# Writing out the first rounds of the last stage of a gated attention and feed-forward layer, with an order of its own for each engine

### What is the reference?

```python
x = x + tanh(g_xattn) * attention(layernorm(x), ctx)        # 16 heads of 32, 2048 rows, 4096 keys
#   attention: q, k, v and the probabilities rounded to 8 bit steps, then @ Wp + bp
x = x + tanh(g_ffn) * ffn(layernorm(x))

def bitlinear158(x, w, b):
    xq = act_quant(rms_norm(x))        # 127 / largest |x| of a row, rounded
    wq = weight_quant(w)               # -1, 0, 1 times one scale
    return einsum('bsd,od->bso', xq, wq) + b

def ffn(x):
    h = silu(bitlinear158(x, w1, b1))          # 512 -> 2048
    h = gelu(h)
    h = layer_norm(h, ln_g, ln_b)
    return bitlinear158(h, w2, b2)             # 2048 -> 512
```

### Which lines change?

The first three rounds of the last stage are taken out of the loops, and on TensorE, ScalarE, GpSimd and VectorE each gets a written order. On TensorE, tile 2 is turned between the turns of tiles 0 and 1, project(2) comes ahead of first_product(0) and project(3) ahead of first_product(1); in round 2, project(4) and project(5) come ahead of first_product(3), and sum_weights stands behind that. On ScalarE, `keep_ints(0)` stands behind the last exponentials, and gelu(0), with both centre(2) and centre(3) around it, stands between silu(0) and silu(1). On GpSimd, scale_out(2) and scale_out(3) move into the loop of attention, and from then on invert_dev is done for one tile at a time. `project(2)` gets a wait for the last scaled scores, because its bank is one of the scores'. The mathematics is the same, and so are all tiles and their sizes.

```diff
@@ -1119,6 +1119,8 @@
                 pe.wait_ge(wp_ready, CT)
             pe.wait_ge(out_kept, i + 1)
             after(pe, x_ready, i)
+            if i == 2:
+                pe.wait_ge(scaled_ready, UNITS * NCH)
         for k in range(first, stop):
             last = pe.matmul(mixed_bank(i), outT[:, k, :], wp[:, k, :], start=(k == 0), stop=(k == CT - 1))
         if stop == CT:
@@ -1205,24 +1207,41 @@
 
     pe.wait_ge(fin_const, 2)
     weigh(UNITS - 5)
-    for i in pair_of(0):
-        turn_ints(i)
-
-    for r in range(1, PAIRS + 3):
+    weigh(UNITS - 4)
+    turn_ints(0)
+    turn_out(2)
+    turn_ints(1)
+
+    project(2)
+    turn_out(3)
+    first_product(0)
+    weigh(UNITS - 3)
+    project(3)
+    weigh(UNITS - 2)
+    first_product(1)
+    weigh(UNITS - 1)
+    turn_ints(2)
+    turn_out(4)
+    turn_ints(3)
+
+    first_product(2)
+    project(4)
+    turn_out(5)
+    project(5)
+    first_product(3)
+    sum_weights()
+    turn_ints(4)
+    turn_ints(5)
+
+    for r in range(3, PAIRS + 3):
         mixed, fed, done = pair_of(r), pair_of(r - 1), pair_of(r - 3)
         for i in range(2):
             if mixed:
                 turn_out(mixed[i])
-            if r == 1:
-                weigh(UNITS - 4 + 2 * i)
             if fed:
                 first_product(fed[i])
             if mixed:
                 project(mixed[i])
-            if r == 1:
-                weigh(UNITS - 3 + 2 * i)
-        if r == 2:
-            sum_weights()
         for i in done:
             second_product(i)
         for i in mixed:
@@ -1299,8 +1318,8 @@
         act.wait_ge(y_ready, i + 1)
         if i % 2:
             act.wait_ge(y_sq_ready, i)
-        elif i == 2 * LAST:
-            act.wait_ge(dev_ready, QT)
+        else:
+            act.wait_ge(dev_ready, i + 2)
         act.activation(squares, rows[i % ROW_BUFS], ACT.Square, accum_out=y_sq[:, i:i + 1]).then_inc(y_sq_ready, 1)
 
     def centre(i):
@@ -1336,21 +1355,64 @@
             centre(0)
         if g == 254:
             centre(1)
-        if g == UNITS - 1:
-            keep_ints(0)
         exponentials(g)
 
+    keep_ints(0)
+    keep_out(2)
     keep_ints(1)
-    for r in range(1, PAIRS + 3):
+
+    keep_heads(UNITS - 4)
+    keep_out(3)
+    silu(0)
+    keep_heads(UNITS - 3)
+    centre(2)
+    gelu(0)
+    centre(3)
+    keep_heads(UNITS - 2)
+    deviate(0)
+    silu(1)
+    keep_heads(UNITS - 1)
+    keep_ints(2)
+    keep_out(4)
+    keep_ints(3)
+
+    gelu(1)
+    deviate(1)
+    square(0)
+    keep_out(5)
+    silu(2)
+    centre(4)
+    square(1)
+    centre(5)
+    silu(3)
+    gelu(2)
+    keep_ints(4)
+    keep_ints(5)
+
+    keep_out(6)
+    gelu(3)
+    deviate(2)
+    deviate(3)
+    silu(4)
+    square(2)
+    keep_out(7)
+    centre(6)
+    silu(5)
+    square(3)
+    gelu(4)
+    centre(7)
+    gelu(5)
+    deviate(4)
+    deviate(5)
+    keep_ints(6)
+    keep_ints(7)
+
+    for r in range(4, PAIRS + 3):
         mixed, fed, normed = pair_of(r), pair_of(r - 1), pair_of(r - 2)
-        if r == 1:
-            keep_heads(UNITS - 4)
         if mixed:
             keep_out(mixed[0])
         if fed:
             silu(fed[0])
-        if r == 1:
-            keep_heads(UNITS - 3)
         for i in normed:
             square(i)
         if mixed:
...
@@ -1448,16 +1506,10 @@
         pool.wait_ge(gelu_ready, i + 1)
         pool.tensor_tensor(mean_neg[:, i:i + 1], h_sum[:, i:i + 1], inv_n[:, :], ALU.mult).then_inc(mean_ready, 1)
 
-    def invert_dev(r):
-        pool.wait_ge(dev_ready, 2 * r + 2)
-        pool.tensor_scalar(both(dev_mean, r), both(dev, r), 1.0 / INNER, EPS, ALU.mult, ALU.add).then_inc(dev_mean_ready, 1)
-        pool.wait_ge(dev_mean_ready, r + 1)
-        pool.tensor_tensor(both(rstd_2, r), both(dev_mean, r), power[:, :], ALU.pow).then_inc(rstd_2_ready, 1)
-
-    def invert_dev_alone(i):
+    def invert_dev(i):
         pool.wait_ge(dev_ready, i + 1)
         pool.tensor_scalar(dev_mean[:, i:i + 1], dev[:, i:i + 1], 1.0 / INNER, EPS, ALU.mult, ALU.add).then_inc(dev_mean_ready, 1)
-        pool.wait_ge(dev_mean_ready, i - LAST + 1)
+        pool.wait_ge(dev_mean_ready, i + 1)
         pool.tensor_tensor(rstd_2[:, i:i + 1], dev_mean[:, i:i + 1], power[:, 0:1], ALU.pow).then_inc(rstd_2_ready, 1)
 
     def invert_rms(r):
@@ -1488,25 +1540,72 @@
             scale_out(1)
         if g == 249:
             negate_mean(0)
+        if g == 252:
+            scale_out(2)
         if g == 253:
             negate_mean(1)
             invert_sd(0)
+        if g == 254:
+            scale_out(3)
     lowest(UNITS - 1)
     unpack_half(UNITS - 3, 0)
     split_inverse(0)
-    scale_out(2)
     unpack_half(UNITS - 3, 1)
     unpack(UNITS - 2)
-    scale_out(3)
     unpack(UNITS - 1)
 
-    for r in range(1, PAIRS + 2):
+    negate_mean(2)
+    scale_out(4)
+    mean(0)
+    negate_mean(3)
+    invert_sd(1)
+    split_inverse(1)
+    invert_dev(0)
+    scale_out(5)
+    pool.wait_ge(pv_ready, UNITS)
+    pool.memset(sum_parts, 0.0).then_inc(fin_const, 1)
+    mean(1)
+    invert_dev(1)
+
+    negate_mean(4)
+    scale_out(6)
+    negate_mean(5)
+    invert_sd(2)
+    split_inverse(2)
+    invert_rms(0)
+    scale_out(7)
+    mean(2)
+    pool.wait_ge(b2_loaded, 16)
+    pool.tensor_scalar(b2, b2, gate_tanh[:, 1:2], 0.0, ALU.mult, ALU.add).then_inc(gated_ready, 1)
+    pool.wait_ge(gated_ready, 1)
+    for i in range(4):
+        add_bias_2(i)
+    mean(3)
+    invert_dev(2)
+    invert_dev(3)
+
+    negate_mean(6)
+    scale_out(8)
+    pool.wait_ge(y_ready, 4)
+    add_bias_2(4)
+    add_bias_2(5)
+    mean(4)
+    negate_mean(7)
+    invert_sd(3)
+    split_inverse(3)
+    mean(5)
+    invert_rms(1)
+    scale_out(9)
+    invert_dev(4)
+    invert_dev(5)
+
+    for r in range(4, PAIRS + 2):
         mixed, fed, normed = pair_of(r), pair_of(r - 1), pair_of(r - 2)
         if mixed:
             negate_mean(mixed[0])
             if r + 1 < PAIRS:
                 scale_out(2 * r + 2)
-        if r >= 3 and fed:
+        if fed:
             pool.wait_ge(y_ready, 2 * r - 2)
             for i in fed:
                 add_bias_2(i)
...
@@ -1584,7 +1675,7 @@
 
     def scale_row(i):
         row = rows[i % ROW_BUFS]
-        dve.wait_ge(rstd_2_ready, i // 2 + 1 if i < 2 * LAST else i - LAST + 1)
+        dve.wait_ge(rstd_2_ready, i + 1)
         dve.wait_ge(u_ready, i + 1)
         dve.scalar_tensor_tensor(row, row, rstd_2[:, i:i + 1], ln_b, ALU.mult, ALU.add).then_inc(y_ready, 1)
 
@@ -1671,11 +1762,61 @@
     for i in pair_of(0):
         quantise_first(i)
     invert_steps(EARLY_TILES, QT)
-    for r in range(1, LAST + 2):
+
+    add_mixed(2)
+    add_mixed(3)
+    largest(2)
+    largest(3)
+    step_first(1)
+    quantise_first(2)
+    quantise_first(3)
+
+    dve.wait_ge(norm_loaded, 32)
+    centre_row(0)
+    scale_row(0)
+    largest_2(0)
+    add_mixed(4)
+    centre_row(1)
+    scale_row(1)
+    add_mixed(5)
+    largest(4)
+    largest(5)
+    step_first(2)
+    quantise_first(4)
+    quantise_first(5)
+    largest_2(1)
+    step_second(0)
+    quantise_second(0)
+    quantise_second(1)
+    dve.wait_ge(fin_const, 3)
+    dve.wait_ge(sums_ready, 1)
+    dve.tensor_copy(sum_hi, ps_o[0:P // 2, :]).then_inc(sum_math, 1)
+    dve.wait_ge(sum_math, 1)
+    dve.tensor_copy(sum_parts[0:1, :], sum_hi[0:1, :]).then_inc(sum_math, 1)
+    dve.tensor_tensor(sum_parts[D:D + 1, :], ps_o[D:D + 1, :], sum_hi[D:D + 1, :], ALU.subtract).then_inc(sum_math, 1)
+
+    centre_row(2)
+    scale_row(2)
+    add_mixed(6)
+    centre_row(3)
+    scale_row(3)
+    largest_2(2)
+    add_mixed(7)
+    largest(6)
+    largest(7)
+    step_first(3)
+    quantise_first(6)
+    quantise_first(7)
+    result(0)
+    largest_2(3)
+    step_second(1)
+    quantise_second(2)
+    quantise_second(3)
+    result(1)
+
+    for r in range(4, LAST + 2):
         mixed, normed, done = pair_of(r), pair_of(r - 2), pair_of(r - 3)
         for i in normed:
-            if i == 0:
-                dve.wait_ge(norm_loaded, 32)
             normalise(i)
         if mixed:
             add_mixed(mixed[0])
...
```

More of the change, by code:

```diff
@@ L1360, in _ @@
                         silu(fed[1])
-                    if r == 1:
-                        keep_heads(UNITS - 2)
                     if r - 1 == LAST:
@@ L1369, in _ @@
                             gelu(i)
-                        if r == 1:
-                            keep_heads(UNITS - 1)
                         if fed:
@@ L1520, in _ @@
                         if r - 1 == LAST:
-                            invert_dev_alone(i)
+                            invert_dev(i)
                     if mixed:
@@ L1527, in _ @@
                         split_inverse(r)
[L1528 to L1538, removed]
+                    if r - 1 != LAST:
+                        for i in fed:
+                            invert_dev(i)
             @block.vector
@@ L1699, in _ @@
                         result(done[1])
```

### What did one profiled run look like?

One profiled execution on the slowest core, in us unless ns is written; L12 is line 12 of the kernel. 1 busy time (PEld: TensorE's weight loads), 2 busy tenths in 40 slices (PEclk: granted clock), 3 DMA queues, 4 the chain that ended last, 5 costly groups with the idle time before them and its releaser, 6 DMA issues.

```text
span 1772.9 us, 34641 instructions
## 1 busy us (share of the span) xinstructions
PE 1536.8 (87%) x13207; PEld 752.9 (42%) x13207; DVE 1627.5 (92%) x2210; ACT 1395.8 (79%) x1352; POOL 1298.5 (73%) x1301
## 2 busy tenths in 40 slices
PE   7989968898898989888889888888888887789996
PEld 3544423444444444444444444444444443333332
DVE  6969878999999999999999989999999999488887
ACT  4568878888898888889888788887888787677874
POOL 1147646898989988988998888898898898453322
PEclk9989977999999999999999999999999999799998
DMA  7568857899958999986798998688898877214233
GB/s 243 192 228 295 283 182 151 168 176 176 164 110 148 179 170 177 178 153 122 143 182 169 173 169 153 113 144 161 144 162 140 152 132 145 71 36 95 52 74 83
DMA packets 721031, 274.22 MB, mean 155 GB/s; under 512 B 675609, under 2 KB 680281, under 8 KB 719586
## 3 DMA queue, kind: packets, MB, share of 16 engines
q1 hardware_dynamic: 719058, 268.81, 74.0%
q10 hardware_dynamic: 1104, 1.57, 0.3%
q0 software_dynamic: 704, 1.62, 0.2%
HBM read 68.21 MB, written 35.95 MB: 59 GB/s over the span
## 4 chain that ended last, share of the span: by engine, by line
DVE 34%; POOL 22%; PE 14%; issue 12%; ACT 2%; DMA 1%; POOLq 0%; SPq 0%; DVEq 0%; ACTq 0%
DVE att_scaled L1665 32%; POOL att_probsT L1397 18%; PE att_scores L1183 4%; PE att_ps_o L1203 3%; PE att_scores L1123 2%; POOL att_low_row L1387 2%; PE att_scores L1143 2%; POOL att_bias_row L1390 1%; PE att_scores L1184 1%; ACT att_pairs L1263 1%; DMA att_pairsT<-att_pairs 1%; DVE att_v_largest L1634 1%; PE att_scores L1085 1%; PE att_ps_v L1113 0%; PE att_ps_v L1203 0%
## 5 line engine op out<-in xcount | busy, mean ns | idle before, releaser
L1665 DVE TENSOR_SCALAR_CACHE_REDUCE att_scaled<-att_scores,layer_nsq 128x1536 f32<-128x1536 f32 (+1 forms) x768 | 1202.6, 1637 | 21.6 <-PE att_scores L1143 13.0
L1263 ACT ACTIVATE att_pairs<-att_scaled,att_bias_row 128x4096 uint8<-128x4096 f32 x256 | 950.4, 3713 | 140.9 <-DMA att_pairsT<-att_pairs 96.9
L1397 POOL CAST att_probsT<-att_pairsT 128x2048 bf16<-128x2048 uint8 x512 | 954.9, 1894 | 105.8 <-DMA att_pairsT<-att_pairs 94.7
L1143 PE MATMUL att_scores<-first_head_area 96*128 96x512 bf16 x1024 | 299.5, 397 | 94.2 <-DVE att_scaled L1665 79.4
L1143 PE MATMUL att_scores<-att_head_area 96*128 96x512 bf16 x1024 | 287.5, 383 | 68.2 <-DVE att_scaled L1665 65.0
L1104 PEld LDWEIGHTS att_ps_o<-att_v_head,att_probsT 128*128 128x128 bf16 x8192 | 242.8, 96 | 66.0 <-POOL att_probsT L1397 3.1
L1104 PE MATMUL att_ps_o<-att_v_head,att_probsT 128*128 128x32 bf16 x8192 | 245.1, 176 | 3.3 <-DMA att_v_head<-layer_w2T 1.7
L1143 PEld LDWEIGHTS att_scores<-first_head_area 96*128 96x128 bf16 x1024 | 81.9, 99 | 255.9 <-DVE att_scaled L1665 173.7
L1143 PEld LDWEIGHTS att_scores<-att_head_area 96*128 96x128 bf16 x1024 | 79.6, 97 | 216.1 <-DVE att_scaled L1665 153.7
L1085 PE MATMUL att_scores<-att_head_area 96*128 96x512 bf16 x621 | 168.4, 380 | 0.0
L1085 PE MATMUL att_scores<-first_head_area 96*128 96x512 bf16 x570 | 159.5, 390 | 0.0
(11 more groups left out here) (190 smaller groups left out, 1578.5 us busy)
## 6 DMA issues: line engine op xcount, KB each, us to landing
layer_w2T<-ctx_T SPq DMA_DIRECT2D x96, 256.0 KB, 3.8
k_rows<-pre_shared SPq DMA_DIRECT2D x32, 392.0 KB, 2.9
kv_weights_ctx_in<-in_ctx_dram SPq DMA_DIRECT2D x32, 256.0 KB, 3.6
ctx_T<-layer_o_sum SPq DMA_DIRECT2D x8, 1024.0 KB, 5.5
pre_w_more<-in_L_ffn_w_dram SPq DMA_DIRECT2D x18, 256.0 KB, 3.2
pre_x_in<-in_x_dram SPq DMA_DIRECT2D x16, 256.0 KB, 4.7
pre_xb<-in_x_dram SPq DMA_DIRECT2D x16, 256.0 KB, 3.6
xb<-pre_xb SPq DMA_DIRECT2D x16, 256.0 KB, 3.3
```

What stands on the lines that cost most here:

```text
L1143: last = pe.matmul(buffer[:, x:x + 512], q_head[slot][:, at:at + P], k_head[slot][:, STARTS[j] + x:STARTS[j] + x + 512], start=True, stop= ...
L1263: act.activation(pairs[g % R_BUFS][:, :].bitcast(U8).rearrange("p (c two) -> p two c", two=2), scaled[u][:, :].rearrange("p (two c) -> p t ...
L1397: pool.tensor_copy(probsT[g % C_BUFS][:, parity * HALF:(parity + 1) * HALF, :].rearrange("p k q -> p (k q)"), bytes_now.rearrange("p (n tw ...
L1665: dve.tensor_scalar(scaled[u][:, STARTS[j]:STARTS[j] + WIDTHS[j]], scores[(g * NCH + j) % 2][:, 0:WIDTHS[j]], kept["nsq"][:, g:g + 1], Non ...
```

### What were the times without the change?

| | before |
|---|---|
| median of 3 runs | 1763.69 us |
| lowest and highest | 1762.63 and 1766.65 us |
| the profiled execution's own time | 1774.66 us |
| its span | 1772.9 us |
| mean granted TensorE clock | 0.965 |
| busy, PE / DVE / ACT / POOL | 1536.8 / 1627.5 / 1395.8 / 1298.5 us |

### What did the forecast say?

TensorE was taken to bound the kernel from the last stage's third round on. About 15 us of idle time and 1 us of low clock, less table loads and some 2 us of delay, netted 13 us or so: 1750.5 us, between 1746.5 and 1757.5.

### Faster or slower?

The kernel needs nearly the same time, 0.4% less.

The changed kernel takes 1760.27 us (median of 17 runs, 1753.62 to 1766.46); the kernel before, run beside it, takes 1765.38 us (17 runs). The ratio is 0.996, 95% interval 0.9948 to 0.9972: some 5 us faster, where 13 were forecast. The predicted 1750.5 us is missed, and the measured time lies outside the range of 1746.5 to 1757.5 us.

A forecast was written before the change was run, and what follows sets the result against it.

The forecast's parts named there:

- holding up the first product of tile 5 costs some 2 us: Last stage: mean(3), behind four bias adds that took 10.98 us before, delays deviate(3), silu(4) and that product by some 2 us.
- the rounds behind keep the rest because they go at TensorE's pace: Last stage, later rounds: the net gain of 13 us or so lasts, because TensorE sets their pace.
- TensorE bounds the later rounds: From the last stage's third round on, TensorE is busy 19.09 of 20 us; VectorE, ScalarE and GpSimd have room.
- The wait ahead of the turn of tile 2, about 10 us: TensorE's 10.07 us idle there is covered by products and the last weighing; the turn comes about 10 us earlier.
- The wait ahead of the turn of tile 4, about 5 us: Round 2: sum_weights and first_product(3) behind project(5) cover most of TensorE's 5.15 us idle, another 5 us gained.
- The first wait gets 1 us longer: TensorE's 5.81 us idle before tile 0's turn grows about 1 us through scale_out in GpSimd's loop.
- The last exponentials end 3 us earlier: End of attention: no longer behind keep_ints(0), the last exponentials end some 3 us earlier.
- TensorE restarts less often at the low clock, 1 us gained: With idle time gone, TensorE has fewer restarts at the low clock, worth about 1 us.
- More table loads, at 1.28 us each: ScalarE changes tables more often in the new order, a cost of 1.28 us each time.

### Why was the prediction wrong?

The main cause of the outcome, stated outright: the change takes 14.7 us of waiting out of the last stage up to the turn of tile 4, and round 3 in its new written order hands 9.0 us of it back (17.4 and 10.3 us in a second trace of the same kernel). Counted from the last scaled scores to the end, that leaves 5.8 us (7.2 us with the second trace), and 5.1 us by the medians, 1760.27 against 1765.38 us, ratio 0.996 (0.9948 to 0.9972). 13 us were forecast.

- **The step that failed: that holding up the first product of tile 5 costs some 2 us, and that the rounds behind keep the rest because they go at TensorE's pace.** Round 3 (from the turn of tile 4 to that of tile 6) took 30.9 us before and 39.9 us after, and TensorE was busy in 31.9 us of these: it no longer set the pace. The mechanism was named rightly, the mean of tile 3 behind the bias adds, then deviate(3), silu(4) and the first product of tile 5. The wait itself was 2.30 us, as priced (3.91 us in the second trace). But the products behind it ran at a granted clock of 0.62 and took 8.2 instead of 5.1 us. Two other waits were priced at nothing: second_product(1) waited 3.54 instead of 1.01 us, as result(0) was written behind the rounding of pair 3 on VectorE, and the turn of tile 5 waited 2.11 instead of 0.92 us, as keep_ints(4) was written behind gelu(2). Against the same round of before, the loss adds up as 1.0 us up to the end of the first product of tile 4, 2.5 us ahead of that of tile 5, 3.1 us in it and 2.5 us ahead of second_product(1), together the 9.0 us but for rounding.
- **What the runs show of it.** With the four bias adds moved behind this spot, the wait for silu(4) fell to 0.20 us, the clock stayed at 1.00, second_product(0) started 6.8 us sooner, and the kernel took 1761.11 us where the changed one took 1766.08 beside it. But the wait for result(0) grew to 7.02 us. With the adds and result(0) both moved, the stage was 4.4 to 5.8 us shorter than in the changed kernel, while the time, 1761.85 us, was no better than with the adds alone. So about half of what round 3 costs is given back by these two orders. The other half is argued and not shown. ScalarE has 30.2 us of work in that round, 22.7 us before, since gelu(3), deviate(2) and deviate(3) moved from the time of TensorE's old wait into it, and tile 7's turn still waited 2.79 and 2.90 us with the adds in either new place. An order of its own for ScalarE there wasn't tried.
- **TensorE bounds the later rounds: right from round 4 on, wrong for round 3 as changed.** The row behind it, 19.09 of 20 us from 1600 to 1620, lies mostly in round 4. There it is 19.04 of 20 us in the changed kernel, and from the turn of tile 8 to the end both kernels take 139.8 to 139.9 us.
- **The wait ahead of the turn of tile 2, about 10 us: right.** It falls from 10.07 to 1.82 us, and the turn comes 10.2 us sooner after the last scaled scores. Of these, 7.9 us are that project(3) ends earlier (22.2 instead of 30.1 us after them), and 2.3 us that its rounding then takes 8.6 and not 10.9 us, with the centring of tile 3 no longer behind both gelus. With project(3) put back behind the first product, all else as changed, the rounding still took 8.6 us, but the turn came 8.5 to 8.9 us later and the kernel was as slow as before (ratio 1.0009, 0.9992 to 1.0026). So this order is what the gain hangs on.
- **The wait ahead of the turn of tile 4, about 5 us: right.** It is gone (5.15 us before), and the turn is 14.7 us ahead in all.
- **The first wait gets 1 us longer: not in the changed kernel's traces.** From the last scaled scores to the turn of tile 0 it is 5.0 us before, 4.8 and 5.0 us after; in the traces of five kernels that differ from it only later it is 5.1 to 6.6 us.
- **The last exponentials end 3 us earlier: right, by 4.1 us.** They end 10.1 us after the last scaled scores before, and 6.0 us after them in the changed kernel.
- **TensorE restarts less often at the low clock, 1 us gained: the other way in round 3.** Its matmuls there are busy 31.9 and 31.7 us in the two traces instead of 28.9, at granted clocks of 0.87 and 0.88 instead of 0.92.
- **More table loads, at 1.28 us each: they came,** eight instead of six up to the turn of tile 6; the forecast gain up to the turn of tile 4 was reached all the same.
- **The range.** 1746.5 to 1757.5 us was too narrow on the side of the old time: one expected price was taken for sure. The loss isn't one of an advance that was too large for the later rounds. With project(3) put back, round 3 started only 7.5 us ahead of before and took 41.2 us all the same, so its cost lies in how it is written. The profiled pair, 21.1 us apart, says nothing for the forecast either: 12.6 us of it lie in attention, which took 1228.7 us in that one trace and 1237.2 to 1245.3 us in the seven others.

### What carries over to other kernels?

When idle time is taken out of the rounds that fill a pipeline, follow each engine through the next round too. Work that an engine used to do during the wait moves behind it, and a new written order can place an instruction behind one that comes late, so that much of the gain is handed back. A short wait on TensorE can cost more than its length, here 2.3 us of wait and 3.1 us of slower products, but it doesn't always: a wait of 3.54 us cost its length alone in one trace, and 1.7 us more in another. Compare traces from a common mark on, and not by their spans, when the part ahead of the mark varies more than the change is worth.

### What did the runs show of the hardware?

- A small GpSimd instruction (128x1) took 0.19 us by itself and 2.24 us when it fell beside a VectorE instruction that reads two SBUF tensors. Four bias adds on GpSimd took 6.96 us in the changed kernel and 11.10 us where they were moved beside four such instructions, which themselves went from 2.35 to between 3.2 and 3.4 us. Both sides lose.
- After a wait of 2.30 us the granted clock of TensorE over the next 9 us was 0.62; with 0.20 us in the same place it was 1.00.
- The fall doesn't follow each wait, nor its length alone. Behind the same wait of 3.53 or 3.54 us, in two traces of one kernel, second_product(1) took 3.63 us in one and 5.31 us in the other. Behind the wait of 2.11 or 2.10 us ahead of the turn of tile 5, the next four matmuls took 1.78 us in one of these traces and 1.03 us in the other.
- The attention part took 1228.7 us in one execution and 1241.3 and 1241.2 us in two others, and 1237.2 to 1245.3 us in five more, the same work each time, with no change of code in most of it.
